# A linear-attention block and a mixture of experts on one core: another opening order, a shared last MLP block, and key-value products in groups of four in eleven buffers

**Profile.** The page is one execution under the profiler, slowest core; times in us unless marked ns, Lnnn a source line. Parts: engine busy times, 40 slices in busy tenths (PEclk is TensorE's granted clock), DMA queues, the critical chain, the costliest instruction groups (busy, mean ns, idle before and its releaser), DMA issues.

```text
span 619.7 us, 9697 instructions
## 1 busy us (share of the span) xinstructions
PE 520.2 (84%) x3228; PEld 416.3 (67%) x3241; DVE 375.2 (61%) x670; ACT 290.2 (47%) x530; POOL 276.9 (45%) x250
## 2 busy tenths in 40 slices
PE   1687679899999888888986679999999997899970
PEld 1453225676767456656852279999999997899970
DVE  3377998679897979753443153335543367657451
ACT  5566126633851254137420075445545386668440
POOL 2022653244242655470243432544744556646543
PEclk9979789899999979997996789999999999899995
DMA  7561432131532242015015322322532345554330
GB/s 235 154 184 39 135 102 68 57 115 34 171 103 68 69 136 70 0 36 170 2 35 171 119 94 85 51 51 35 138 88 35 52 118 163 178 164 106 47 51 10
DMA packets 40820, 57.92 MB, mean 93 GB/s; under 512 B 6645, under 2 KB 27146, under 8 KB 40650
## 3 DMA queue, kind: packets, MB, share of 16 engines
q1 hardware_dynamic: 31498, 47.07, 24.0%
q0 software_dynamic: 9280, 10.31, 9.5%
HBM read 46.41 MB, written 12.26 MB: 95 GB/s over the span
## 4 chain that ended last, share of the span: by engine, by line
PE 42%; issue 13%; POOL 6%; DVE 4%; DMA 4%; ACT 2%; POOLq 0%; DVEq 0%; ACTq 0%
PE up_ps L366 4%; PE up_ps L367 4%; PE up_ps L368 4%; POOL routing_table L550 2%; PE ring L366 2%; PE ring L368 2%; PE ring L367 2%; PE mix_ps L368 2%; PE ring L626 2%; PE mix_ps L366 2%; PE res_ps L368 2%; PE mix_ps L367 2%; PE res_ps L367 2%; PE res_ps L366 2%; POOL qs L542 2%
## 5 line engine op out<-in xcount | busy, mean ns | idle before, releaser
L542 POOL TENSOR_TENSOR qs<-state_all,q_sb 128x512 f32<-128x512 f32 x64 | 94.4, 1479 | 158.2 <-DVE state_all L1345 155.3
L589 POOL DMA_INDIRECT out_dram<-y_out,row_out x42 | 76.5, 1821 | 80.9 <-DVE y_out L1662 69.2
L1345 DVE TENSOR_TENSOR_SCAN state_all<-decay,kv 128x512 f32<-128x512 f32 x64 | 83.4, 1312 | 0.1
L1247 ACT CAST hidT<-hid 128x1024 fp32r<-128x1024 f32 x42 | 42.1, 1054 | 65.1 <-PE res_ps L368 59.6
L1324 DVE TENSOR_TENSOR kv<-vrep,k_sb 128x512 f32<-128x512 f32 x64 | 64.3, 1047 | 0.0
L576 POOL DMA_INDIRECT landing<-normed_rows,row_in x46 | 49.0, 1066 | 24.4 <-POOL row_in L573 16.1
L550 POOL DMA_INDIRECT routing_table<-record,where x32 | 37.9, 1184 | 48.3 <-DVE where L1480 40.4
L1647 DVE TENSOR_TENSOR hidT<-hid,hidT 128x1024 fp32r<-128x1024 f32 x42 | 49.6, 1222 | 12.8 <-ACT hidT L1247 12.8
L366 PE MATMUL up_ps<-xT,ew 128*128 128x256 f32 x168 | 48.5, 289 | 9.0 <-DVE xT L1633 7.3
L366 PE MATMUL ring<-ew,hidT 128*128 128x256 f32 x168 | 48.7, 290 | 2.7 <-DVE hidT L1647 2.7
L368 PE MATMUL up_ps<-xT,ew 128*128 128x256 f32 x168 | 48.0, 286 | 0.0
(11 more groups left out here) (234 smaller groups left out, 1387.4 us busy)
## 6 DMA issues: line engine op xcount, KB each, us to landing
vrep<-v_rows SPq DMA_DIRECT2D x64, 256.0 KB, 3.4
raw_e<-in_L_ffn_fc_w_dram SPq DMA_DIRECT2D x16, 1024.0 KB, 5.8
xin<-in_L_attn_x_dram SPq DMA_DIRECT2D x4, 512.0 KB, 5.4
v_rows<-vT SPq DMA_DIRECT2D x8, 256.0 KB, 3.2
out_dram<-x SPq DMA_DIRECT2D x4, 512.0 KB, 3.2
normed_rows<-x SPq DMA_DIRECT2D x4, 512.0 KB, 3.4
raw<-in_L_attn_W_dram SPq DMA_DIRECT2D x2, 704.0 KB, 6.7
b_bc<-in_L_ffn_fc_b_dram SPq DMA_DIRECT2D x1, 1024.0 KB, 6.0
```

The lines of the kernel that those rows point to most:

```text
L542: nc.gpsimd.tensor_tensor(qs[d % QS][:, 0:w], state(b, d), q_sb[b % 2][:, 0:w], ALU.mult).then_inc(qs_ready, 1)
L589: nc.gpsimd.indirect_dma_start(out=out_rows, out_offset=bass.IndirectOffsetOnAxis(ap=row_out[:, h:h + 1], axis=0), in_=y_out[:, h, :], in_ ...
L1345: V.tensor_tensor_scan(state(b, d), decay[b % 2][:, 0:w], kv[n % 4][:, 0:w], initial, ALU.mult, ALU.add).then_inc(state_ready, 1)
```

**Timings so far.**

| | before |
|---|---|
| median of the timed runs | 626.44 us (624.97 to 626.9) |
| the profiled execution's own time | 621.47 us |
| its span | 619.7 us |
| PE busy | 520.2 us (84%) |
| DVE busy | 375.2 us (61%) |
| ACT busy | 290.2 us (47%) |
| POOL busy | 276.9 us (45%) |
| mean granted TensorE clock | 0.937 of full speed |

**Computes.**

```python
def attn(x, Wq, Wk, Wkg1, Wkg2, bkg2, Wv, Wg, bg, Wo, ln1_w, ln2_w, W1, W3, W2):   # d 256, 16 heads, hidden 704
    xn = rmsnorm(x, ln1_w)
    q, k = xn @ Wq, xn @ Wk * scaling
    gk = log_sigmoid(xn @ Wkg1 @ Wkg2 + bkg2) / 16.0
    v, g = xn @ Wv, xn @ Wg + bg
    def step(S, inp):                       # over the 512 positions, S: (B, H, 8, 16)
        qt, kt, vt, gt = inp
        S = S * exp(gt)[..., None] + kt[..., None] * vt[..., None, :]
        return S, einsum('bhk,bhkd->bhd', qt, S)
    o = normalize_per_head(scan(step, S0, (q, k, v, gk)))
    x = x + (silu(g) * o) @ Wo
    xn2 = rmsnorm(x, ln2_w)
    return x + silu(xn2 @ W1) * (xn2 @ W3) @ W2

def moe(x):                                 # 8 experts, 2 for each token, hidden 1024
    top_val, top_idx = top_k(x @ gate_w + gate_b, 2)
    score = softmax(top_val)
    return sum over e of (gelu(x @ fc1_w[e] + fc1_b[e]) @ fc2_w[e] + fc2_b[e]) * score * alpha[e]

x = x + attn(layernorm(x), ...)             # x: (4, 512, 256) float32
x = x + moe(layernorm(x))
```

**Change tried.**

- The spread values get eleven buffers instead of four, and the products overwrite them in place; the `kv` buffers go. A buffer is loaded anew when its scan is done, no longer when its product is.
- Products are made in groups of four, ahead of every fourth scan (the first eight in smaller steps).
- The last 64 columns of W1 and of W3 lie side by side in one block of 128 columns: one product gives both halves, the sixth gate product goes, and VectorE multiplies partitions 64 to 127 with 0 to 63.
- At the opening the gate's low-rank product comes before the second half of the values, and the first two scans before the weight split of the output gate.
- Ahead of the experts TensorE waits for the packed table as a whole and runs fewer dummy products around the first transposes.
- The stores of x2 and x3 are issued later in the list of spread loads.

```diff
--- before.py
+++ after.py
@@ -44,7 +44,7 @@
     COLS = T // P + 4 * PAIR
     NOWHERE = 1 << 20
     QS = 8
-    NR = 4
+    NR = 11
     ORDER = [m * DB + q for m in range(2) for q in list(range(0, DB, 2)) + list(range(1, DB, 2))]
 
     UNITS = [4, 4, 4, 4]
@@ -114,7 +114,6 @@
         q_sb = [s1(f"q_sb{i}", [P, L]) for i in range(2)]
         vT = s1("vT", [P, KB, L])
         vrep = [s1(f"vrep{i}", [P, L]) for i in range(NR)]
-        kv = [s1(f"kv{i}", [P, L]) for i in range(4)]
         state_all = s1("state_all", [P, HD, L // 2])
 
         def state(u, d):
@@ -141,7 +140,7 @@
         xin = [s1(f"xin{i}", [P, UNITS[i], D]) for i in range(U)]
         wo = s1("wo", [P, 2, D])
         w1 = [s1(f"w1{i}", [P, KB, MB * P], F32R) for i in range(2)]
-        w3 = [s1(f"w3{i}", [P, KB, MB * P], F32R) for i in range(2)]
+        w3 = [s1(f"w3{i}", [P, KB, (MB - 1) * P], F32R) for i in range(2)]
         w2 = s1("w2", [P, MB, D])
         silu_gT = [s1(f"silu_gT{i}", [P, 2, L]) for i in range(2)]
         gate_sb = s1("gate_sb", [P, KB, E])
@@ -191,7 +190,7 @@
             v_mean = sb("v_mean", [P, KB * H], F32, early)
             raw_g = sb("raw_g", [P, KB, D], F32, early)
             raw_1 = sb("raw_1", [P, KB, MB * P], F32, early)
-            raw_3 = sb("raw_3", [P, KB, MB * P], F32, early)
+            raw_3 = sb("raw_3", [P, KB, (MB - 1) * P], F32, early)
             fill = sb("fill", [P, E * COLS, 4], I32, early)
         ogT = s1("ogT", [P, 2, L])
         oT_sq = s1("oT_sq", [P, 2, L])
@@ -419,7 +418,9 @@
             sp.dma_start(raw_g[:], Wg.rearrange("(k p) n -> p k n", p=P)).then_inc(ld_g, 16)
             load(1)
             sp.dma_start(raw_1[:, :, 0:MLP], W1.rearrange("(k p) n -> p k n", p=P)).then_inc(ld_w1, 16)
-            sp.dma_start(raw_3[:, :, 0:MLP], W3.rearrange("(k p) n -> p k n", p=P)).then_inc(ld_w3, 16)
+            w3_rows = W3.rearrange("(k p) n -> p k n", p=P)
+            sp.dma_start(raw_1[:, :, MLP:MB * P], w3_rows[:, :, (MB - 1) * P:MLP]).then_inc(ld_w1, 16)
+            sp.dma_start(raw_3[:], w3_rows[:, :, 0:(MB - 1) * P]).then_inc(ld_w3, 16)
 
             def store_v(b):
                 for m in range(2):
@@ -431,7 +432,7 @@
                 if d % DB == 0:
                     sp.wait_ge(v_stored[d // DB], 16 * (b + 1))
                 if n >= NR:
-                    sp.wait_ge(kv_ready, n - NR + 1)
+                    sp.wait_ge(state_ready, n - NR + 1)
                 rows = v_dram[b][H * ORDER[d]:H * (ORDER[d] + 1), :].unsqueeze(1).broadcast_to([H, KD, WIDTH[b]])
                 sp.dma_start(vrep[n % NR][:, 0:WIDTH[b]], rows).then_inc(ld_vrep[n % NR], 16)
 
@@ -469,15 +470,15 @@
             sp.dma_start(gb_bc[:], gate_b.partition_broadcast(P)).then_inc(ld_route, 16)
             sp.dma_start(al_bc[:], alpha.partition_broadcast(P)).then_inc(ld_route, 16)
             sp.dma_start(gate_sb[:], gate_w.rearrange("(k p) n -> p k n", p=P)).then_inc(ld_route, 16)
-            sp.wait_ge(pads_set, 4)
+            sp.wait_ge(pads_set, 2)
             sp.dma_start(table_view, fill[:]).then_inc(filled, 16)
             for p in range(U):
                 for d in range(NR, HD):
                     spread_v(p, d)
-                    if d == NR + 1:
+                    if d == HD - 3:
                         if p >= 2:
                             store_x2(p - 2)
-                    elif d == NR + 3:
+                    elif d == HD - 1:
                         if p >= 2:
                             store_x3(p - 2)
                 if p + 1 < U:
@@ -504,8 +505,6 @@
             nc.gpsimd.memset(gather_k[:], 1.0).then_inc(ones_set, 1)
             nc.gpsimd.memset(ones_bf[:], 1.0).then_inc(ones_set, 1)
             nc.gpsimd.memset(earlier[:], 1.0).then_inc(ones_set, 1)
-            nc.gpsimd.memset(raw_1[:, :, MLP:MB * P], 0.0).then_inc(pads_set, 1)
-            nc.gpsimd.memset(raw_3[:, :, MLP:MB * P], 0.0).then_inc(pads_set, 1)
             pool.wait_ge(ones_set, 5)
             nc.gpsimd.affine_select(out=ident[:], in_=ident[:], compare_op=ALU.not_equal, fill=1.0, base=0,
                                     pattern=[[-1, P]], channel_multiplier=1).then_inc(const_ready, 1)
@@ -527,7 +526,7 @@
             nc.gpsimd.iota(token_id[:], pattern=[[P, T // P]], base=0, channel_multiplier=1).then_inc(const_ready, 1)
             nc.gpsimd.memset(record[:], 0).then_inc(const_ready, 1)
             nc.gpsimd.memset(fill[:], 0).then_inc(pads_set, 1)
-            pool.wait_ge(pads_set, 3)
+            pool.wait_ge(pads_set, 1)
             nc.gpsimd.memset(fill[:, :, 1:2], NOWHERE).then_inc(pads_set, 1)
 
             def query(b, d):
@@ -824,15 +823,15 @@
                     mlp_up(b, f)
                 if f >= 2:
                     mlp_down(b, f - 2)
-                if f < MB:
+                if f < MB - 1:
                     mlp_gate(b, f)
 
             pe.wait_ge(vec_ready, 1)
             zn_turn(0)
             low_rank(0)
             values(0, 0)
+            gate_in(0)
             values(0, 1)
-            gate_in(0)
             queries(0)
             keys(0)
             gates(0, 0)
@@ -949,16 +948,10 @@
                 if e < 2 * UNITS[-1]:
                     pe.wait_ge(scattered, e + 1)
                     keep_busy(ring[1][:], 3)
-            pe.wait_ge(ld_table, 16)
+            pe.wait_ge(packed, E)
+            keep_busy(ring[1][:], 6)
+            turn(0, first=True)
             keep_busy(ring[1][:], 3)
-            for e in range(E):
-                pe.wait_ge(packed, e + 1)
-                keep_busy(ring[1][:], 1)
-            pe.wait_ge(row_in_ready, 1)
-            keep_busy(ring[1][:], 2)
-            keep_busy(ring[1][:], 4)
-            turn(0, first=True)
-            keep_busy(ring[1][:], 4)
             for e in range(E):
                 before = lasts[e - 1] if e > 0 else -1
                 pe.wait_ge(ew1_split, e + 1)
@@ -1090,7 +1083,7 @@
                     nc.scalar.activation(x1[:, t, :], x1[:, t, :], ACT.Copy, scale=rms[:, 1, t:t + 1]).then_inc(zn2_ready, 1)
 
             def mlp_high(b):
-                late(act, h3_ps, MB * b)
+                late(act, h1_ps, MB * b)
                 for kb in range(KB):
                     act.wait_ge(zn2T_ps, KB * b + kb + 1)
                     nc.scalar.activation(zn2T[0][:, kb, 0:WIDTH[b]], up_ps[kb][:, 0:WIDTH[b]], ACT.Copy,
@@ -1099,7 +1092,8 @@
             def mlp(b, f):
                 act.wait_ge(h1_ps, MB * b + f + 1)
                 late(act, prod_ready, MB * b + f - 1)
-                nc.scalar.activation(act1[f % 2][:, 0:WIDTH[b]], up_ps[0][:, 0:WIDTH[b]], ACT.Silu).then_inc(act1_ready, 1)
+                K = P if f < MB - 1 else MLAST
+                nc.scalar.activation(act1[f % 2][0:K, 0:WIDTH[b]], up_ps[0][0:K, 0:WIDTH[b]], ACT.Silu).then_inc(act1_ready, 1)
 
             def route_norm(b):
                 act.wait_ge(ln2_var, T0[b + 1])
@@ -1139,14 +1133,14 @@
             act.wait_ge(ld_qk, 48)
             nc.scalar.copy(wqk[0][:], raw_qk[:]).then_inc(split_raw, 1)
             values(0, 0)
+            gate_soft(0)
             values(0, 1)
             queries(0)
-            gate_soft(0)
             decays(0)
             keys(0)
+            variance(1)
             act.wait_ge(ld_g, 16)
             nc.scalar.copy(wg[0][:], raw_g[:].rearrange("p k (h d) -> p k d h", d=HD)).then_inc(split_raw, 1)
-            variance(1)
             mean_square(1)
             normed(1)
             gates(0, 0)
@@ -1195,9 +1189,8 @@
                 if coming < U:
                     values(coming, 1)
                 if p == 0:
-                    for i, (raw, w, ld) in enumerate([(raw_1, w1, ld_w1), (raw_3, w3, ld_w3)]):
-                        act.wait_ge(ld, 16)
-                        act.wait_ge(pads_set, 2)
+                    for raw, w, ld, n in [(raw_1, w1, ld_w1, 2), (raw_3, w3, ld_w3, 1)]:
+                        act.wait_ge(ld, 16 * n)
                         nc.scalar.copy(w[0][:], raw[:]).then_inc(w_mlp_hi, 1)
                 for f in range(MB):
                     if head >= 0:
@@ -1319,17 +1312,22 @@
                 if d == 0:
                     dve.wait_ge(k_ready, b + 1)
                 dve.wait_ge(ld_vrep[n % NR], 16 * (n // NR + 1))
-                late(dve, state_ready, n - 3)
                 w = WIDTH[b]
-                V.tensor_tensor(kv[n % 4][:, 0:w], vrep[n % NR][:, 0:w], k_sb[b % 2][:, 0:w], ALU.mult).then_inc(kv_ready, 1)
+                V.tensor_tensor(vrep[n % NR][:, 0:w], vrep[n % NR][:, 0:w], k_sb[b % 2][:, 0:w], ALU.mult).then_inc(kv_ready, 1)
 
             def scan(b, d):
                 n = HD * b + d
                 if n == 0:
                     key_value(0, 0)
                     key_value(0, 1)
-                if n % 2 == 0:
-                    for ahead in (n + 2, n + 3):
+                if n == 1:
+                    key_value(0, 2)
+                    key_value(0, 3)
+                elif n == 2:
```

(34 more changed lines are left out.)

**Outcome.** New time over old: 1.0098, so slower.

| | before | changed |
|---|---|---|
| median of the timed runs | 625.71 us (624.05 to 626.9) | 632.79 us (629.73 to 635.09) |
| ratio, with 95% interval | | 1.0098 (1.0055 to 1.014) |
| the profiled execution's own time | 621.47 us | 632.17 us |
| its span | 619.7 us | 630.4 us |
| PE busy | 520.2 us | 527.4 us |

The account below looks back on a forecast made before the run. VectorE and TensorE were taken to bind in turn in attention, TensorE in the MLP. Savings of 8 + 1.6 + 2.8 + 1.5, about 14 us, gave 612.5 us, range 604 to 621.

Parts of the forecast that it names:

- The 8 us for the first unit: First unit's attention: products done earlier, four taking roughly 4.6 us against 6.7, and earlier scans were to save 8 us.
- The 1.5 us for units two to four: Units two to four: 1.6 us of TensorE saved each, less about 1.3 us of products ahead; net 1.5 us together.
- The new opening fills gaps: First unit's opening: scanning before the weight splits should fill some following gaps; counted within the 8 us.
- Last unit, 1.6 us less from the shared block: Last unit's MLP: the sixth gate product, 313.48 to 315.06 us, goes and saves 1.6 us of TensorE.
- First expert, 2.8 us less from fewer dummy products: First expert's start: six dummy products instead of seventeen after the last table copy start the transposes about 2.8 us earlier.
- The way to slower: MLP products delayed some 3 us per unit, lower TensorE clock, opening's gain lost; about 630 us, slower given 0.07.

**Why the prediction was wrong.**

The main cause of the slower time is the groups of four: in them VectorE's key-value products stand between scans in one unbroken chain of operations with both inputs in SBUF, the on-chip memory, and GpSimd's query product, the next step of the head, is kept waiting until the chain ends. At the end of the third unit's scans one query took 7.11 us instead of about 1.3, VectorE then idled 5.02 us for the head's sums, and from VectorE's last product of the MLP to its scaling of the head by the head's norm it took 16.36 us instead of 9.98. Three copies out of PSUM (TensorE's result memory), put ahead of such groups to interrupt the chain, made the changed kernel 5.9 us faster in the same job (623.34 against 629.2 us), although they add work; of the 5.75 us that they gained between the first and the fourth scaled head of the profiles, 3.56 lie in that one stretch. With them the changed kernel is 0.5% faster than the kernel before (0.9949, 0.9918 to 0.9979); without them it measured 1.0098 (1.0055 to 1.014) and, in a later job, 1.0037 (0.9997 to 1.0078). With the old opening order in both, groups of four took 630.18 us and pairs 627.63.

Two terms of the sum failed. The 8 us for the first unit left the scans at their old length beside a GpSimd that had been put off; the first head came 1.4 us later instead. The 1.5 us for units two to four priced a group by 1.3 us of products and put GpSimd's wait behind VectorE's chain at nothing; that part became 6.8 us longer.

The prediction's steps:

- *First unit, 8 us less, since GpSimd runs dry in a group and four products take 4.6 us instead of 6.7.* The group's price was right (4.55 us); the saving did not come. The 8 us were not added up from rows; the step that failed is to leave the scans at their old length: GpSimd's queries, postponed by the group, run one after another beside the four scans, and those took 6.62 us in place of 4.66 for two pairs. Four states took 11.02 us, as before (2 x 5.53): the products lost 2.17 us and the scans gained 1.96. From the eighth scan's end to the first scaled head it was 31.84 us instead of 30.99. The two engines keep one another out, and what a group spares the products, the scans pay.
- *The new opening fills gaps.* The first scan began at 30.87 us instead of 35.09, but the weight split of the output gate then stood behind it, and the next unit's rows were split at 40.04 us instead of 38.41. With the new opening the first head was scaled 1.4 us later, not 8 us earlier. With the old opening put back the ratio was 1.0059 instead of 1.0098 or 1.0037, and with pairs the new opening took 628.42 us and the old 627.63, so its own price is not told apart from noise.
- *Last unit, 1.6 us less from the shared block.* Right: from the split of the MLP's rows to VectorE's last product of the MLP 27.44 us became 25.94, 1.5 us less.
- *First expert, 2.8 us less from fewer dummy products.* About right: from the table's first copy to the first tile's split 10.12 us became 8.01, 2.1 less, and 6.89 us in the second profile of the changed kernel. But the stretch ahead of it, from the last MLP product to that copy, grew from 32.37 to 34.43 us, for which the sum had no term.
- *Units two to four, net 1.5 us less, 1.6 us of TensorE each from the shared block.* From the first scaled head to the third unit's last MLP product it was 177.56 us instead of 170.72, 6.8 us more. The busy TensorE in the first unit's MLP (36.84 of 37.00 us) was read as the limit, but at the end of the MLP VectorE set it: before, from VectorE's product of the fifth block (139.65 us) to that of the sixth (145.38) VectorE was never idle. With pairs and the shared block the stretch from the split of the MLP's rows to VectorE's last product stayed at 32.85 us in that unit, against 32.54. It was the groups that shortened it, to 30.15 us, and the second unit's to 30.57, and then lost more behind it.
- *The way to slower: bursts of four delay the MLP's products by 3 us a unit, and TensorE falls to its lower clock.* Not so: the MLP's products came sooner in the first two units. It was the queries of GpSimd that the bursts delayed. The other two parts of this case came in some measure: the opening gained nothing by the first scaled head, and the granted clock was lower around the long wait. In the changed kernel 209 to 222 us had 0.76, with TensorE busy for 8.32 of the 13 us, and before 207 to 217 us had 1.00. That the 630 us given for this case lie near the measured 632.79 is luck, since the delay that was to make most of it was not there.

```profile
209.00:222.00 13.00, 8.32 (x29) 3.45 (x29) 7.95 (x12) 0.60 (x1) 12.61 (x6) 0.76 0.26 82
```

How the two engines shut each other out: when a query runs, a scan that starts beside it takes 2.23 us instead of 1.21, and a product 1.68 to 1.78 instead of 0.69; the two long queries waited for the end of VectorE's chain. The Trainium skill, page "SBUF — State Buffer", section "SBUF: two separate sides", says that VectorE operations with two SBUF inputs and GpSimd operations that read SBUF take one pair of ports as "an exclusive lock, not a bandwidth split", for a whole instruction. The trace agrees on exclusion (the scan of 2.23 us), but here the wait went beyond one instruction: the query of 7.11 us began 0.19 us ahead of the chain and still waited through seven operations (a scan, four products, two scans), and got in when they ended. With a copy out of PSUM between, it got in at the copy and took 2.47 us.

What stays open: why a query sometimes gets in between two products (1.63 us in the kernel before) and sometimes waits for the whole chain; both long ones began 0.2 us before a scan. Whether any other break of the chain, with both operands in SBUF or a mere pause, would let the query in as the copy did was not measured. With each later unit's first group moved behind the unit's first scan the kernel was level with the kernel before (0.9985, 0.9945 to 1.0025) although the 7.10 us query stayed, so part of the groups' price seems to lie in where they stand ahead of the next unit's split; how much was not measured alone.

A loss that is not the groups' stands in all profiles of changed kernels, those with pairs too: from the last MLP sum to the router's logits 11.2 to 11.7 us instead of 9.6. The sixteen router products took 3.58 us instead of 1.95, at a granted clock of 0.50 (332.7 to 336.5 us), the lower of TensorE's two levels, where the kernel before had 1.00, the upper. In the 10.7 us ahead of them TensorE was busy for 7.83 us, and before for 7.30 of 10.5. Why the clock fell there only in the changed kernels stays open.

**What to carry to other kernels.**

When two engines keep one another out of SBUF, count the sum of both, not the faster side: here four states took 11.02 us in a group and 11.06 in two pairs. Batching one engine's operations moves the waits to the other, and the price is set by which of the two ends on the path. Look for chains of VectorE operations with two SBUF operands next to a GpSimd step that others wait for; an operation with a PSUM operand between is worth a try, since three of them took 5.9 us off this kernel. A TensorE that is busy all through a window can still have a product that nobody waits for: look at what the reader of that product was doing when it was done.

**What the runs showed of the hardware that was not expected.**

- A GpSimd product of 128 x 512 float32 took 7.11 us beside a chain of seven VectorE operations, and ended 1.06 us after it; alone it takes 1.26 to 1.3 us.
- A VectorE copy from PSUM of 0.69 us in the chain was enough to let the product in: it took 2.47 us, and three such copies took 5.9 us off the kernel.
- The scan is slowed by GpSimd as a product is: 2.23 us instead of 1.21.
